# Small products of a decoder layer padded to the full 128 by 128 array of TensorE

## The chip, the cores and the metric

The kernel runs on the 8 cores of one Trainium2 chip, which has two dies of four cores (cores 0 to 3 and 4 to 7). The metric is the device time of one execution in microseconds (us), taken on the slowest core. Each core has a matrix engine (TensorE, PE in the profile, with its weight loads as PEld), a vector engine (VectorE, DVE), a scalar engine (ScalarE, ACT), a general engine (GpSimd, POOL), and a sync engine (SP) that issues DMA transfers here. Results of PE land in PSUM banks, everything else lives in SBUF; both have 128 partitions ("rows" below).

## The reference

One post-norm decoder layer on an input of 4 sequences, 512 tokens and 512 features:

- `x = layernorm(x + attention(x))`: latent attention with 16 heads. The query comes from 192 latent features (`wq_a`, a norm, `wq_b`), keys and values from 128 latent features plus 64 rotated ones.
- `x = layernorm(x + cross(x, ctx))`: cross attention with 16 heads of 32 features on a context of 64 rows, 48 of them of a main group and 16 of a second group, each with its own softmax. The projected queries and keys of every head are normalised over their 32 features, with weights and biases.
- `x = layernorm(x + experts(x))`: a gate over 8 columns that keeps 6 routed experts, and a shared expert.

All arithmetic is to the accuracy of fp32.

## The kernel before

Each core takes 256 tokens of one sequence, and all its 512 tokens for keys and values. Every fp32 operand of a large product is split into a rounded part (`_hi`) and a rest (`_lo`), and three products of them are added up in PSUM; `three` gives these steps. A product that is not split runs in plain fp32, and the trace then shows two records for each such matmul. There are three phases, each a block in which every engine runs its own list of instructions in order and waits on semaphores; nothing is planned by a scheduler, the order is written out.

**Attention** (`attention_phase`). After the projections to latents, the loop `for n in range(H): period(n)` runs over the 16 heads. In a period PE turns the probabilities of head n (L399), makes the scores of head n+1 (L385), adds the output of head n-2 (L433), makes the values of head n-1 (L423), and weighs the latents by the probabilities of head n (`weigh`, L412). In the periods n = 0, 2, 4, 6, 8 and 10 it also makes the queries of a pair of heads (`q_project`, L361); the queries of pairs 0 and 1 are made ahead of the loop. The 192 query latents do not fit 128 rows: the last 64 are held as `qaT[:, 1, :]`, with the hi part in rows 0 to 63 and the lo part in rows 64 to 127, so that one 128-row product gives both, and a second product on 64 rows (`w_lo[0:QR2]`) gives the third term. That 64-row product occurs once for each head, two to a `q_project`. In the periods 2 to 5 `project_ctx` (L456, L458) projects the context, and begins with a product on the 64 rows of `sel` and `rows`, which adds the bias. Near the end `turn_context_keys` (L466) and `project_bias` (L475) prepare the keys.

**Cross attention** (`cross_phase`). PE projects the queries in four blocks (`project_q`, L1160 with 64 rows, then L1166), sums their squares by head with a mask of 16 columns (`variance`, L1172), makes the scores in 4 blocks of 2 token tiles each (`open_scores`, L1144: three products; `end_scores`, L1198: one fp32 product on 16 rows), and turns the deviations (`turn_deviation`, L1180: 16 rows and 16 columns). DVE takes the maxima of the scores and subtracts them (`shift`, L1372 and L1376), later sums and scales the exponentials (`invert`, L1382, L1384, L1120), and takes the low parts of turned probabilities (`split_probs`, L1389) and of heads (`split_heads`, L1394). `open_outputs` (L1207, L1208) starts the output sums, the second with 64 rows. PE also runs `fill` products, whose results nobody reads.

**Experts** (`ffn_phase`). Gate and up products (L1631), down products (L1646), the gate's logits on 8 columns (L1677) and their transposes on 8 rows (L1682).

SP issues the small constants in one row in `attention_phase` (L269 to L275): `rows_raw` after POOL has cleared it (L1010), then the second weights, then `sel`, masks, context, norm weights, head mask, value mask, then the tables and the weights of the first pairs. POOL's next work after its memset is `wa_lo` (L1013).

## Time and profile before

| what | value |
|---|---|
| time before, median of 3 runs | 293.7 us (292.78 to 294.73) |
| span of the profiled execution, slowest core | 293.5 us |
| spans of the 8 cores | 286.5 to 293.5 us |
| PE busy | 263.0 us (90%), 1477 matmuls |
| PE weight loads busy | 213.4 us (73%) |
| DVE busy | 207.9 us (71%) |
| ACT busy | 166.4 us (57%) |
| POOL busy | 141.4 us (48%) |
| data moved by DMA | 28.55 MB |

The span runs from the first to the last instruction of a core; the profiled execution's own time is not listed apart from it, and its span lies 0.2 us under the median of the runs. A matmul's record overlaps the next one's, so a busy share of PE near 100% does not say that the array is full: the distance from one start to the next tells that. "PEclk" is the clock granted to PE, as a share of 2.4 GHz.

### The profile page before, as it was taken

What the parts mean: (1) busy time and instruction counts of PE and PEld (TensorE: products, weight loads), DVE (VectorE), ACT (ScalarE), POOL (GpSimd) and SP (SyncE); (2) the same over time, 40 slices, a digit from 0 to 9 for tenths busy, and PEclk for the clock granted to TensorE, in tenths of its full rate; (3) what the DMA queues carried; (4) which work ended last, traced back from release to release, by engine and by line L of the source; (5) the groups of instructions that cost most, each with busy time, mean ns of one, the idle gap of its engine ahead of it and who ended that gap; (6) DMA issues with size and microseconds to landing.
All of it is one profiled execution on the core that took longest, in us unless ns stands there. A gap on an engine that the chain in (4) does not pass through costs nothing. (4 is left out here: it accounts for less than half of the span.)

```text
span 293.5 us, 4346 instructions; the slowest of 8 cores (286.5 to 293.5 us)
## 1 busy us (share of the span) xinstructions
PE 263.0 (90%) x1477; PEld 213.4 (73%) x1477; DVE 207.9 (71%) x404; ACT 166.4 (57%) x339; POOL 141.4 (48%) x101
## 2 busy tenths in 40 slices
PE   5396878999999999999987999999889998999992
PEld 5395456787678777887775776646779978999992
DVE  0468898957677898989984443745645999984634
ACT  2157788865748686868776624324637464432332
POOL 1223248765291848775926565222322566643320
PEclk9999799999999999999999999659999999888887
DMA  5991115407236111121004066200013656552001
GB/s 96 277 302 45 46 26 187 146 16 210 73 107 189 41 70 38 73 56 52 2 1 143 2 142 186 112 2 0 0 43 129 211 200 218 160 146 71 2 0 71
DMA packets 15154, 28.55 MB, mean 97 GB/s; under 512 B 2614, under 2 KB 5366, under 8 KB 15132
## 3 DMA queue, kind: packets, MB, share of 16 engines
q1 hardware_dynamic: 15132, 28.27, 32.0%
q8 instruction: 12, 0.20, 0.3%
q14 instruction: 10, 0.08, 0.1%
HBM read 26.82 MB, written 0.52 MB: 93 GB/s over the span
## 5 line engine op out<-in xcount | busy, mean ns | idle before, releaser
L1631 PE MATMUL GU<-xT_hi,gu_hi 128*128 128x256 f32 x112 | 29.6, 294 | 2.1 <-issue 1.6
L1007 POOL TENSOR_TENSOR wvo_lo<-wvo_raw,wvo_hi 128x1280 fp32r<-128x1280 f32 x8 | 23.5, 2942 | 14.6 <-ACT wvo_hi L632 14.6
L643 ACT ACTIVATE X<-X,neg_max 128x512 f32<-128x512 f32 x32 | 21.1, 660 | 15.2 <-DVE neg_max L847 14.5
L1631 PE MATMUL GU<-xT_hi,gu_lo 128*128 128x256 f32 x112 | 29.4, 292 | 0.0
L1512 POOL TENSOR_TENSOR gu_lo<-gu_raw,gu_hi 128x1536 fp32r<-128x1536 f32 (+1 forms) x8 | 25.3, 3168 | 8.1 <-ACT gu_hi L1502 5.7
L861 DVE TENSOR_TENSOR pT_lo<-TR,pT_hi 128x512 fp32r<-128x512 f32 x32 | 21.8, 682 | 6.0 <-ACT pT_hi L650 5.8
L1631 PEld LDWEIGHTS GU<-xT_hi,gu_hi 128*128 128x128 f32 x112 | 22.8, 204 | 3.2 <-issue 2.0
L856 DVE TENSOR_SCALAR probs<-X,inv 128x512 f32<-128x512 f32 x32 | 24.0, 751 | 1.1
L233 POOL TENSOR_TENSOR q_lo<-q_rot,q_hi 128x512 fp32r<-128x512 f32 x8 | 10.2, 1277 | 27.5 <-ACT q_hi L614 27.5
L1895 POOL TENSOR_TENSOR fh_lo<-h,fh_hi 128x256 fp32r<-128x256 f32 x12 | 9.3, 772 | 29.4 <-DVE fh_hi L1779 29.4
L1631 PEld LDWEIGHTS GU<-xT_hi,gu_lo 128*128 128x128 f32 x112 | 22.9, 204 | 0.2
L847 DVE TENSOR_REDUCE neg_max<-X 128x1 f32<-128x512 f32 x32 | 21.8, 680 | 1.2 <-PE X L385 1.2
L399 PE MATMUL TR<-ident,probs 128*128 128x128 f32 x128 | 19.4, 274 | 3.3 <-DVE k_lo L835 1.3
L412 PE MATMUL M<-pT_hi,c_hi 128*128 128x256 f32 x64 | 19.2, 301 | 1.6 <-DVE pT_lo L861 1.6
L399 PEld LDWEIGHTS TR<-ident,probs 128*128 128x128 f32 x128 | 15.0, 140 | 6.9 <-issue 3.9
L1530 DVE TENSOR_TENSOR dn_lo<-dn_raw,dn_hi 128x1024 fp32r<-128x1024 f32 x8 | 18.6, 2327 | 1.8 <-ACT dn_hi L1525 1.6
L650 ACT ACTIVATE pT_hi<-TR 128x512 fp32r<-128x512 f32 x32 | 18.1, 592 | 3.1 <-PE TR L399 2.9
L1631 PE MATMUL GU<-xT_lo,gu_hi 128*128 128x256 f32 x112 | 18.8, 293 | 0.0
L412 PE MATMUL M<-pT_lo,c_hi 128*128 128x256 f32 x64 | 18.1, 282 | 0.0
L412 PE MATMUL M<-pT_hi,c_lo 128*128 128x256 f32 x64 | 18.1, 282 | 0.0
L1724 ACT ACTIVATE silu<-GU,bias 128x256 f32<-128x256 f32 x16 | 7.3, 472 | 17.6 <-PE GU L1631 17.5
L1631 PEld LDWEIGHTS GU<-xT_lo,gu_hi 128*128 128x128 f32 x112 | 16.3, 205 | 0.0
(370 smaller groups left out, 820.1 us busy)
## 6 DMA issues: line engine op xcount, KB each, us to landing
gu_raw<-in_wgu_dram SPq DMA_DIRECT2D x6, 1024.0 KB, 7.5
wvo_raw<-in_wvo_dram SPq DMA_DIRECT2D x8, 640.0 KB, 4.1
dn_raw<-in_wdn_dram SPq DMA_DIRECT2D x6, 512.0 KB, 5.3
wqk_raw<-in_wqk_dram SPq DMA_DIRECT2D x8, 320.0 KB, 6.9
stage<-in_xwkv_dram SPq DMA_DIRECT2D x2, 1024.0 KB, 6.6
stage<-in_x_dram SPq DMA_DIRECT2D x2, 512.0 KB, 10.1
stage<-in_xwq_dram SPq DMA_DIRECT2D x1, 1024.0 KB, 6.9
stage<-in_xwo_dram SPq DMA_DIRECT2D x1, 1024.0 KB, 5.0
```

The source lines that it names most:

```text
L233: engine.tensor_tensor(q_lo[:, j % 2, :, :], q_rot[:, :, :], f32(q_hi[:, j % 2, :, :]), ALU.subtract)\
L399: mm = pe.transpose(TR[t][:, k * P:(k + 1) * P], probs[:, t, k * P:(k + 1) * P], ident[:, :])
L412: mm = pe.matmul(latent, lhsT, rhs, start=k == 0 and i == 0, stop=k == TT - 1 and i == 2)
L643: act.activation(S[t][:, :], S[t][:, :], ACT.Exp, bias=neg_max[:, n % 2, t:t + 1], scale=1.0, accum_out=total[:, n % 2, t:t + 1]).then_inc ...
L650: act.activation(pT_hi[:, :, t * P:(t + 1) * P], TR[t][:, :].rearrange("p (k q) -> p k q", k=TT), ACT.Copy).then_inc(s["pT_hi_kept"], 1)
L847: dve.tensor_reduce(neg_max[:, n % 2, t:t + 1], S[t][:, :], AX.X, ALU.max, negate=True)\
L856: dve.tensor_scalar(probs[:, t, :], S[t][:, :], inv[:, n % 2, t:t + 1], None, ALU.mult)\
L861: dve.tensor_tensor(pT_lo[:, :, t * P:(t + 1) * P], TR[t][:, :].rearrange("p (k q) -> p k q", k=TT), f32(pT_hi[:, :, t * P:(t + 1) * P]), ...
L1007: pool.tensor_tensor(wvo_lo[:, j % 2, :], wvo_raw[:, j % 2, :], f32(wvo_hi[:, j % 2, :]), ALU.subtract)\
L1512: pool.tensor_tensor(gu_lo[:, k % 2, 0:POOL_D, 0:width(k)], gu_raw[:, k % 2, 0:POOL_D, 0:width(k)], f32(gu_hi[:, k % 2, 0:POOL_D, 0:width( ...
L1530: dve.tensor_tensor(dn_lo[:, k % 2, :, :], dn_raw[:, k % 2, :, :], f32(dn_hi[:, k % 2, :, :]), ALU.subtract).then_inc(s["dn_lo"], 1)
L1631: mm = pe.matmul(GU[k % 2 * HT + a][:, u * NQ:(u + 1) * NQ], lhsT, rhs, start=i == 0, stop=i == len(steps) - 1)
```

## The change

The operands and outputs of the small products are widened to 128 rows or columns, with zeros in what is added, or with rows that already hold something harmless: the second query product runs over all 128 rows of `w_lo` and `qaT_hi[:, 1, :]` (it then also adds the low by low term), the transposes of query latents, context and context keys take full tiles, the context is laid twice into 128 rows. The arrays `rows`, `sel`, `head_mask`, `bk`, `devT`, `over_scale` and `mask_b` get 128 rows or columns. POOL clears three of them ahead, and SP waits for that (`padded`) before it loads `sel` and what follows. `sel_raw` and `k_sq` share room with other arrays. The gate's products in `ffn_phase` (L1677, L1682) are not touched.

```diff
-        rows_raw = m.sb("rows_raw", [2 * LOW, D])
-        sel_raw = m.sb("sel_raw", [2 * LOW, QT + BIASES - 1, P])
+        rows_raw = m.sb("rows_raw", [P, D])
...
-        k_sq = m.sb("k_sq", [P, D])
+        sel_raw, k_sq = v_wide[:, :, :, :].rearrange("p d j c -> p (d j) c")[:, 0:QT + BIASES - 1, :], rows_raw
...
-            for dst, name in ((sel_raw[:, :, :], "sel"), (masks[:, :], "xmasks"), (ctx_in[:, :], "ctx"),
-                              (ln_wb[:, :, :], "xln_wb"), (head_mask[:, :, :], "head_mask"),
+            sp.wait_ge(s["padded"], 3)
+            for dst, name in ((sel_raw[0:2 * LOW, :, :], "sel"), (masks[:, :], "xmasks"), (ctx_in[:, :], "ctx"),
+                              (ln_wb[:, :, :], "xln_wb"), (head_mask[:, :, 0:XH], "head_mask"),
                               (vmask[:, :, :], "vmask")):
...
-                    mm = pe.transpose(LB[1][0:QR2, t * P:(t + 1) * P], qc[:, t, P:QR], ident[:, :])
+                    mm = pe.transpose(LB[1][:, t * P:(t + 1) * P], qc[:, t, P:2 * P], ident[:, :])
...
-                    steps += [(w_hi[:, r:r + DK], qaT_hi[:, 1, :]), (w_lo[0:QR2, r:r + DK], qaT_hi[0:QR2, 1, :])]
+                    steps += [(w_hi[:, r:r + DK], qaT_hi[:, 1, :]), (w_lo[:, r:r + DK], qaT_hi[:, 1, :])]
...
-                    mm = pe.transpose(M[:, k * KEYS:(k + 1) * KEYS], ctx_in[:, k * P:(k + 1) * P],
-                                      ident[0:KEYS, 0:KEYS])
+                    mm = pe.transpose(M[:, k * P:(k + 1) * P], ctx_in[:, k * P:(k + 1) * P], ident[:, :])
...
-                    mm = pe.transpose(QK[:, d * KEYS:(d + 1) * KEYS], k_sel[0:KEYS, d * P:(d + 1) * P],
-                                      ident[0:KEYS, 0:KEYS])
+                    mm = pe.transpose(QK[:, d * P:(d + 1) * P], k_sel[:, d * P:(d + 1) * P], ident[:, :])
...
-                    mm = pe.matmul(TR[1][0:XH, d * KEYS:(d + 1) * KEYS], mask_b[:, d, :], kT[:, d, :], start=True,
+                    mm = pe.matmul(TR[1][:, d * KEYS:(d + 1) * KEYS], mask_b[:, d, :], kT[:, d, :], start=True,
                                    stop=True)
...
-            for c in range(2):
-
-                op = act.activation(ctxT[:, :, c * KEYS:(c + 1) * KEYS],
-                                    M[:, 0:CT * KEYS].rearrange("p (k n) -> p k n", n=KEYS), ACT.Copy)
-            op.then_inc(s["ctx_kept"], 1)
+            act.activation(ctxT[:, :, :], M[:, 0:CT * P].rearrange("p (k n) -> p k n", n=P), ACT.Copy)\
+               .then_inc(s["ctx_kept"], 1)
...
+            dve.wait_ge(s["padded"], 2)
+            dve.tensor_scalar(mask_b[:, :, 0:XH], head_mask[:, :, 0:XH], ln_wb[:, 1, 0:1], None, ALU.mult)\
...
             pool.memset(rows_raw[:, :], 0.0).then_inc(s["rows_set"], 1)
-            pool.wait_ge(s["rows_set"], 1)
+            pool.memset(head_mask[:, :, :], 0.0).then_inc(s["padded"], 1)
+            pool.memset(mask_b[:, :, :], 0.0).then_inc(s["padded"], 1)
+            pool.memset(sel_raw[:, :, :], 0.0).then_inc(s["padded"], 1)
             pool.wait_ge(s["wa_split"], 1)
...
-        devT = m.sb("xdevT", [XH, NQ])
-        over_scale = m.sb("over_scale", [XH, XH])
+        devT = m.sb("xdevT", [P, NQ])
+        over_scale = m.sb("over_scale", [P, XH])
...
-                mm = pe.matmul(V[0][0:XH, 0:NQ], head_mask[:, d, :], sq[:, d, :], start=d == 0, stop=d == DT - 1)
+                mm = pe.matmul(V[0][:, 0:NQ], head_mask[:, d, :], sq[:, d, :], start=d == 0, stop=d == DT - 1)
...
-            act.activation(devT[:, :], V[0][0:XH, 0:NQ], ACT.Sqrt, bias=eps[0:XH, 0:1], scale=1.0 / HD)\
+            act.activation(devT[:, :], V[0][:, 0:NQ], ACT.Sqrt, bias=eps[:, 0:1], scale=1.0 / HD)\
...
-                "rows": m.sb("rows", [2 * LOW, D], F32R), "sel": m.sb("sel", [2 * LOW, QT + BIASES - 1, P], F32R),
-                "ln_wb": m.sb("xln_wb", [P, 2, 3]), "head_mask": m.sb("head_mask", [P, DT, XH]),
-                "bk": m.sb("xbk", [XH, DT, P // HD, KEYS])}
+                "rows": m.sb("rows", [P, D], F32R), "sel": m.sb("sel", [P, QT + BIASES - 1, P], F32R),
+                "ln_wb": m.sb("xln_wb", [P, 2, 3]), "head_mask": m.sb("head_mask", [P, DT, P]),
+                "bk": m.sb("xbk", [P, DT, P // HD, KEYS])}
...
-               "in_ctx_dram": np.ascontiguousarray(context[b]),
+               "in_ctx_dram": np.ascontiguousarray(np.concatenate([context[b], context[b]])),
```

## Rows read from the trace of the kernel before

**Rows 1.** The page's parts 1 and 2: PE's line, and its clock in 40 slices.
```profile
PE 263.0 (90%) x1477; PEld 213.4 (73%) x1477; DVE 207.9 (71%) x404; ACT 166.4 (57%) x339; POOL 141.4 (48%) x101
PEclk9999799999999999999999999659999999888887
```

**Rows 2.** Spans and mean granted clock of the cores: the slowest and the fastest.
```profile
core 0: 293.5 us, clock 0.939
...
core 3: 286.5 us, clock 0.960
```

**Rows 3.** Busy times by window, core 0; each window from one `weigh` to the next.
```profile
core 0: us, PE busy (x) PEld busy (x) DVE busy (x) ACT busy (x) POOL busy (x), PEclk, DMA share, GB/s
71.05:81.01 9.96, 9.69 (x52) 7.07 (x50) 6.75 (x13) 7.97 (x17) 1.84 (x2) 1.00 0.39 130
...
118.69:126.42 7.73, 7.55 (x47) 6.30 (x46) 7.56 (x16) 6.96 (x17) 4.69 (x5) 1.00 0.02 5
132.68:138.94 6.26, 5.86 (x37) 4.93 (x36) 6.12 (x13) 5.49 (x14) 3.24 (x3) 1.00 0.06 25
```

**Rows 4.** PE in order of time around a 64-row product: start, length, operation, rows*columns.
```profile
61.95 0.28 PE L361 MATMUL QK<-qaT_hi,wqk_hi 128*128 128x256 f32 x1
62.16 0.38 PE L361 MATMUL QK<-qaT_hi,wqk_lo 64*128 64x256 f32 x1
62.48 0.38 PE L412 MATMUL M<-pT_hi,c_hi 128*128 128x256 f32 x1
62.70 0.28 PE L412 MATMUL M<-pT_lo,c_hi 128*128 128x256 f32 x1
```

**Rows 5.** Groups of PE by shape: the two largest of the small products.
```profile
L1198 PE MATMUL X<-xbk,xdevT 16*128 16x256 f32 x16 | 7.6, 568 | 0.0
L361 PE MATMUL QK<-qaT_hi,wqk_lo 64*128 64x256 f32 x16 | 6.1, 380 | 0.0
```

**Rows 6.** PE in order of time in the scores: starts of four token tiles.
```profile
183.93 0.39 PE L1144 MATMUL X<-kb_hi,xqT_hi 128*128 128x256 f32 x1
...
185.10 0.58 PE L1144 MATMUL X<-kb_hi,xqT_hi 128*128 128x256 f32 x1
...
187.19 0.58 PE L1144 MATMUL X<-kb_hi,xqT_hi 128*128 128x256 f32 x1
...
189.28 0.58 PE L1144 MATMUL X<-kb_hi,xqT_hi 128*128 128x256 f32 x1
```

**Rows 7.** Busy times by window in the scores, core 0, with the granted clock.
```profile
190.00:195.00 5.00, 5.00 (x14) 2.96 (x13) 2.51 (x8) 0.00 (x0) 1.54 (x3) 0.50 0.01 3
```

**Rows 8.** Busy times by window, core 0: queries to first maxima, then to the last split.
```profile
169.92:182.62 12.70, 12.70 (x77) 9.55 (x77) 5.05 (x11) 4.94 (x11) 8.58 (x3) 1.00 0.68 163
182.62:210.18 27.56, 26.05 (x96) 16.35 (x96) 16.77 (x46) 10.58 (x30) 6.16 (x12) 0.75 0.11 43
```

**Rows 9.** DVE in order of time in the second window of rows 8, with its waits.
```profile
182.62 0.76 DVE L1372 TENSOR_REDUCE mx<-X 128x8 f32<-128x384 f32 x2 [3.07 <-PE X L1198]
...
196.19 0.69 DVE L1389 TENSOR_TENSOR xpT_lo<-xQ,xpT_hi 128x512 fp32r<-128x512 f32 x1 [3.61 <-ACT xpT_hi L1311]
...
209.76 0.42 DVE L1394 TENSOR_TENSOR xqT_lo<-xV,xqT_hi 128x256 fp32r<-128x256 f32 x1 [1.15 <-ACT xqT_hi L1316]
```

**Rows 10.** PE in order of time at the end of the gate's 8-column products.
```profile
220.84 0.28 PE L1677 MATMUL X<-xT_hi,wg_lo 128*8 128x256 f32 x1
220.96 0.28 PE L1631 MATMUL GU<-xT_hi,gu_hi 128*128 128x256 f32 x1
```

**Rows 11.** POOL and the DMA queue of SP at the start.
```profile
1.95 0.52 POOL L1010 MEMSET rows_raw<- 64x512 f32 x1 [0.47 <-POOLq L1910]
11.27 2.09 POOL L1013 TENSOR_TENSOR xwq_lo<-qc,xwq_hi 128x384 fp32r<-128x384 f32 x1 [8.81 <-DVE xwq_hi L927]
...
7.94 0.72 SPq L274 DMA_DIRECT2D sel_raw<-in_sel_dram  x1
```

**Rows 12.** Busy times of core 0 in a window of the experts, with the granted clock.
```profile
250.00:255.00 5.00, 5.00 (x31) 4.60 (x31) 4.93 (x9) 2.98 (x2) 3.32 (x3) 0.81 0.58 155
```

**Rows 13.** PE in order of time after the key bias products.
```profile
163.79 0.50 PE L433 MATMUL Y<-wvo_hi,o_hi 128*128 128x512 f32 x1 [0.38 <-DVE o_lo L871]
```

More of the change, by code:

```diff
@@ L128, in attention_phase @@
         x_in, xwkv = stage, stage[:, :, :].rearrange("p (k j) n -> p k j n", k=CT)
-        rows_raw = m.sb("rows_raw", [2 * LOW, D])
-        sel_raw = m.sb("sel_raw", [2 * LOW, QT + BIASES - 1, P])
+        rows_raw = m.sb("rows_raw", [P, D])
         masks = m.sb("xmasks", [P, 2])
-        ctx_in = m.sb("ctx_in", [KEYS, CD])
+        ctx_in = m.sb("ctx_in", [P, CD])
         ctxT = m.sb("ctxT", [P, CT, P])
@@ L138, in attention_phase @@
         kT_hi, kT_lo = m.split("xkT", [P, DT, KEYS])
-        mask_b = m.sb("xmask_b", [P, DT, XH])
-        row_head = m.sb("row_head", [XH, P // HD])
+        mask_b = m.sb("xmask_b", [P, DT, P])
+        row_head = m.sb("row_head", [P, P // HD])
         v_wide = m.sb("v_wide", [P, DT, 2, P])
-        k_sq = m.sb("k_sq", [P, D])
+        sel_raw, k_sq = v_wide[:, :, :, :].rearrange("p d j c -> p (d j) c")[:, 0:QT + BIASES - 1, :], rows_raw
         mean = m.sb("mean", [P, DT * XH])
@@ L206, in attention_phase @@
             "moments", "sd_done", "rows_set", "rows_loaded", "context_loaded", "centred",
-            "rows_kept", "small_made", "turned_ctx", "ctx_kept", "stage_loaded", "kv_done", "kv_masked", "kv_joined", "kv_parts", "k_scaled", "turned_k",
+            "padded", "rows_kept", "small_made", "turned_ctx", "ctx_kept", "stage_loaded", "kv_done", "kv_masked", "kv_joined", "kv_parts", "k_scaled", "turned_k",
             "k_squared", "xwq_hi_kept", "xwq_lo_kept")}
@@ L714, in keep_context_keys @@
                     op = act.activation(kT[:, :, o:e],
-                                        QK[:, 0:DT * KEYS].rearrange("p (d k) -> p d k", k=KEYS)[:, :, o:e],
+                                        QK[:, 0:DT * P].rearrange("p (d k) -> p d k", k=P)[:, :, o:e],
                                         ACT.Identity, bias=ln_wb[:, 1, g:g + 1], scale=ln_wb[:, 0, g:g + 1])
@@ L726, in keep_bias @@
                     act.activation(bk[:, :, h, :],
-                                   TR[1][0:XH, 0:DT * KEYS].rearrange("h (d k) -> h d k", k=KEYS), ACT.Copy,
+                                   TR[1][:, 0:DT * KEYS].rearrange("h (d k) -> h d k", k=KEYS), ACT.Copy,
                                    scale=row_head[:, h:h + 1])
@@ L962, in _ @@
             dve.wait_ge(s["context_loaded"], 96)
-            dve.tensor_scalar(mask_b[:, :, :], head_mask[:, :, :], ln_wb[:, 1, 0:1], None, ALU.mult)\
+            dve.wait_ge(s["padded"], 2)
+            dve.tensor_scalar(mask_b[:, :, 0:XH], head_mask[:, :, 0:XH], ln_wb[:, 1, 0:1], None, ALU.mult)\
                .then_inc(s["small_made"], 1)
-            dve.tensor_reduce(row_head[:, :], ident[0:XH, 0:XH].rearrange("p (d h) -> p h d", d=DT), AX.X, ALU.add)\
+            dve.tensor_reduce(row_head[:, :], ident[:, 0:XH].rearrange("p (d h) -> p h d", d=DT), AX.X, ALU.add)\
                .then_inc(s["small_made"], 1)
@@ L1399, in _ @@
                 dve.memset(eps[:, i:i + 1], value).then_inc(s["set"], 1)
-            dve.tensor_scalar(over_scale[:, :], ident[0:XH, 0:XH], 1.0 / X_SCALE, None, ALU.mult).then_inc(s["set"], 1)
+            dve.tensor_scalar(over_scale[:, :], ident[:, 0:XH], 1.0 / X_SCALE, None, ALU.mult).then_inc(s["set"], 1)
             dve.wait_ge(kept["xwo_loaded"], 16)
```

## The prediction

> **What bounds the kernel now.** I read the page's busy shares first: PE is busy for 90% of the span, more than any other engine, but its clock line shows two places under full speed, one around slices 26 and 27 and one in the last third [rows 1]. The spans of the cores come next: core 0 is the slowest at 293.5 us, core 3 the fastest at 286.5 [rows 2], and nothing of the change differs between cores, so I work on core 0. The profiled span stands 0.2 us under the median of 293.7, and I carry that over.
>
> Then the windows from one `weigh` to the next. In period 4 PE is busy 9.69 of 9.96 us and DVE 6.75: PE bounds it. In period 10 PE and DVE stand at 7.55 and 7.56 of 7.73: both bound it. In period 12, without a query product, DVE has 6.12 of 6.26 [rows 3]. So time taken from PE is worth itself in the early periods and little in the late ones.
>
> Last, the starts of single matmuls, since busy shares hide what a small product costs. Full products of 256 columns follow each other at 0.12 us. Around a 64-row one the starts are 61.95, 62.16, 62.48 and 62.70: 0.75 us for three steps that take 0.35 at 0.12 each [rows 4]. The reader is to see that the neighbours pay, not the small product's length: **a trip from full size to small and back costs 0.40 us**, 0.20 at each change of size. In the scores a token tile takes 185.10 - 183.93 = 1.17 us at full clock, where its three split products (0.35) and one fp32 product of 256 columns (0.43) need 0.78: again 0.39 over. From 185.10 on a tile takes 2.09 us [rows 6], and the granted clock is 0.50, the 1.2 GHz level, with PE shown as busy throughout [rows 7]. At half clock the same content is 1.49 us, so a trip costs 0.60 there.
>
> **The change, part by part.** *Attention loop.* Each `q_project` holds two 64-row products, 16 in all [rows 5]; six of its eight calls lie in the loop, in periods 0 to 10 even. `project_ctx` adds one in each of the periods 2 to 5. That is 16 trips, 6.4 us of PE. What reaches the path, period by period: period 0, where DVE is nearly full from the startup, 0.1; periods 2 and 4 three trips each, 1.2 and 1.2; periods 3 and 5 one each, 0.4 and 0.4; period 6 two, 0.8; period 8, where DVE is about to bound, 0.4; period 10, 7.73 against 7.56 of DVE, 0.15 [rows 3]. The sum is **4.6 us**; the bounds are 6.4 (all of PE's trips) and half of my value, 2.3, if a wait of DVE or ACT follows close in every period.
>
> *Startup.* Two calls of `q_project`, the latents' transposes and the context's: ScalarE, which loads a table there, and the rotation are later than PE, so I take 0; the bounds are a gain of 1.6 (four trips) and a loss of 0.3. POOL's three new memsets are priced by the one of 512 columns, 0.52 us: 512, 512 and 896 columns make 1.9 us, from 2.5 to 4.4. POOL's next work starts at 11.27 after a wait of 8.81, and SP reaches `sel` at 7.94 [rows 11], so the wait for `padded` is already met: 0. If that cover were gone, everything SP issues behind it would come 1.9 us later. The head mask goes into strided pieces; nothing needs it before the late startup: 0. The context copy of ScalarE becomes one instruction instead of two, off the path: 0. Its other widened operations keep their columns, and take the same time.
>
> *End of the attention.* The key transposes lose a trip (0.40) and stream 128 columns instead of 64, four times 0.055: 0.2 us gained. The bias products' trip is hidden, since the output product behind them starts at 163.79 after waiting for the low values of DVE [rows 13]: 0. Its heavier weight loads are hidden by the same wait.
>
> *Queries to first maxima, 12.70 us, PE busy throughout* [rows 8]. Three of the four 64-row products of `project_q`, the two groups of `variance`, the first two `end_scores` and the turned deviations: twelve changes of size at 0.20 give **2.4 us**. One doubt stands in the trace: the gate's 8-column products are followed by a full one at 0.12 us, 220.84 to 220.96 [rows 10], so narrow columns alone need not cost; without them it is 1.8.
>
> *First maxima to last split, 27.56 us.* DVE waits in it, 3.61 us at 196.19 [rows 9], for ScalarE and through it for PE at half clock. There are two savings: the changes of size go, and **the clock may hold**. Before it fell at 185.1 PE ran the first scores, where the 16-row products and the changes around them took most of the time. Afterwards every product there has 128 rows and they stand close. I take it that the clock holds. PE's content from there to the last split is then about 15.8 us (opens 1.8, ends 2.6, fills 0.65, transposes 1.7, the output's opening 2.1, attending 2.8, outputs 4.1), less than DVE's 16.77 [rows 8]. DVE becomes the bound, with what it must still wait for: two turns through PE and ScalarE at the end (1.15 the last [rows 9], the other like it, 2.1 together) and some 0.2 at handovers: 19.1. The gain is **8.5 us**. The bounds are 10.8 (DVE with no wait) and 3.6, below.
>
> Before and after, the products are the same in number and in streamed columns but for the transposes. The Trainium skill, page "TensorEngine Tiling (Array Packing)", section Theoretical Speedup, says that a product with a contraction of 64 or less can run up to 2 times as fast in row tiles, which speaks against padding. The gain there is that of tiles running side by side, which the starts of the 64-row product do not show [rows 4]; by that rule, at half the 0.12 us for each of the 16 in `q_project`, the sum would lose an estimated 1.0 us.
>
> *Sum*: 4.6 + 0.2 + 2.4 + 8.5 = 15.7 us. 293.5 - 15.7 = 277.8 for the span, **278.0 us** for the median. The experts' phase is untouched.
>
> **The rivals.**
> *The clock falls all the same*, because PE is shown as busy before it falls and yet it does [rows 7]. Then the last term shrinks to the 11 changes of size between 185.1 and 199, at 0.30 each: 3.3, and 0.3 for the later two, 3.6 in all. Sum 10.8, time 282.9. For it: nothing in the padding adds busy time. Against: the loop's windows have as much or less PE in them [rows 3] at full clock, and the one thing that sets the scores apart is the small rows. The Trainium skill, "TensorE: Matmul & The Clock Gate", Part 1, says the gate follows how busy the engine has been; by that rule alone this rival would come true.
>
> *DVE follows close* in the loop: 2.3 in place of 4.6, time 280.3. For it: the 7.56 of period 10; against: period 4 [rows 3].
>
> *The limiter comes early, and the kernel is slower.* Core 0 has a granted clock of 0.81 in the experts [rows 12] from about 246 us on. Denser full-array work could bring it earlier. Its price is 1/0.81 - 1 = 0.23 us for each us that PE bounds. It decides once it starts some 80 us earlier, when 0.23 x 80 = 18.4 eats the gain and 1% more. From the start of the loop at 47.6 it would be (246 - 16 - 47.6) x 0.23 x 0.9 = 38: 316 us. Against: the loop is already dense on all eight cores, and holds 1.00 [rows 3]. The skill's same page names a limiter at 13/16 of the clock that follows the current drawn by dense work on a die; the level agrees with 0.81.
>
> *The change does not do what it says*: the gaps belong to something else than size, and stay. 293.7. Against: fp32 and transposed full products show no gap beside split ones, only small ones do.
>
> **How the numbers follow.** Forecast 0.66, with its own range of 274 to 282; the clock falls 0.15; DVE follows close 0.11; no effect 0.04; limiter 0.04. The range of 273 to 285.5 takes in the first three with the bounds of the loop (6.4 instead of 4.6, and some startup below; 2.3 with the fallen clock above leaves out the rest). About 1%, or 2.9 us, is what can be told from no change here. Faster 0.92, same 0.04, slower 0.04.
>
> **What would show it.** Three-step distances of 0.35 in place of 0.75 around L361; period 4 at 8.8 us, period 10 at 7.6; token tiles of 0.78 us in the scores, the clock at 1.00 from 170 to 205, and DVE with hardly a wait there; the first maxima 2.4 us earlier against the phase's start, the last split 10.9. A clock of 0.50 in the scores, waits of DVE before the turning in each even period, or 0.81 in the loop would each make one step wrong. If PE's gaps are gone and the span has moved by less than 8 us, the bound was misread.

## The result and the profile after

The changed kernel takes **280.7 us** (median of 4 executions, 279.2 to 281.6) where the kernel before takes 294.2 beside it (293.7 in the three shown ahead). The ratio is 0.956, 95% interval 0.950 to 0.962, some 13 us less. Executions in which the cores of one die were held at a lower clock are left out of all ratios and of the times given with the experiments; the medians of 280.7 and 294.2 still hold one each, of 281.6 and of 313.6 us. A second measurement of the changed kernel, made later, gives 0.955 (0.952 to 0.958).

The page of the slowest core, parts 1 and 2, against [rows 1]: PE is busy for less of a shorter span, and its clock line has lost the dip of the scores; what is left under full speed stands in the startup, at slices 11 and 12 (69 to 83 us) and at slice 23 (the end of the attention).

```profile
PE 244.1 (88%) x1477; PEld 208.4 (75%) x1477; DVE 209.6 (75%) x404; ACT 166.3 (60%) x338; POOL 143.5 (52%) x104
PEclk9999799999689999999999899999999999999999
```

Spans and mean granted clocks of the cores, against [rows 2]:

```profile
core 0: 274.6 us, clock 0.978
...
core 3: 278.1 us, clock 0.973
...
core 7: 274.0 us, clock 0.977
```

The slowest core is now core 3, which was the fastest: core 0 won 18.9 us, core 3 only 8.4. Cut at marks that both traces have, these are the parts (us):

| stretch | core 0 before, after | core 3 before, after | forecast gain |
|---|---|---|---|
| start to first `weigh` | 47.6, 46.5 | 45.2, 44.4 | 0 |
| first to last `weigh` | 110.9, 108.1 | 110.5, 112.7 | 4.6 |
| last `weigh` to queries | 11.4, 11.4 | 11.4, 12.5 | 0.2 |
| queries to first maxima | 12.70, 10.37 | 12.70, 10.38 | 2.4 |
| first maxima to last split | 27.56, 19.11 | 27.58, 19.10 | 8.5 |
| last split to experts | 6.46, 6.46 | 6.47, 6.46 | 0 |
| experts to VectorE's last instruction | 74.0, 69.7 | 69.7, 69.7 | 0 |

Behind the last row the result is stored, 2.9 us in every span.

**The scores went as forecast.** Busy times by window, core 0 of the changed kernel, against [rows 8] (columns as in [rows 3]):

```profile
166.10:176.47 10.37, 10.37 (x77) 10.02 (x77) 5.00 (x11) 4.95 (x11) 7.68 (x3) 1.00 0.65 203
176.47:195.58 19.11, 17.17 (x96) 13.32 (x96) 16.50 (x46) 10.60 (x30) 7.08 (x13) 1.00 0.16 59
```

The granted clock is 1.00 in both, and DVE has work for 16.50 of the 19.11 us. Token tiles follow each other at 0.79 us (177.20 to 177.99; 1.17 and then 2.09 in [rows 6]); the closing product has 128 rows:

```profile
177.20 0.47 PE L1142 MATMUL X<-kb_hi,xqT_hi 128*128 128x256 f32 x1
...
177.74 0.60 PE L1196 MATMUL X<-xbk,xdevT 128*128 128x256 f32 x2
177.99 0.47 PE L1142 MATMUL X<-kb_hi,xqT_hi 128*128 128x256 f32 x1
```

Of DVE's waits [rows 9] two turns through PE and ScalarE at the end are left, 2.11 us together; the 3.61 is gone:

```profile
192.99 0.69 DVE L1387 TENSOR_TENSOR xpT_lo<-xQ,xpT_hi 128x512 fp32r<-128x512 f32 x1 [0.97 <-ACT xpT_hi L1309]
...
195.16 0.42 DVE L1392 TENSOR_TENSOR xqT_lo<-xV,xqT_hi 128x256 fp32r<-128x256 f32 x1 [1.14 <-ACT xqT_hi L1314]
```

**The loop did not.** PE's gaps are gone; PE in order of time around a low product of the query latents, against [rows 4], with three steps in 0.35 us:

```profile
59.49 0.28 PE L361 MATMUL QK<-qaT_hi,wqk_hi 128*128 128x256 f32 x1
59.61 0.28 PE L361 MATMUL QK<-qaT_hi,wqk_lo 128*128 128x256 f32 x1
59.73 0.28 PE L361 MATMUL QK<-qaT_hi,wqk_hi 128*128 128x256 f32 x1
59.84 0.28 PE L361 MATMUL QK<-qaT_lo,wqk_hi 128*128 128x256 f32 x1
```

But period 4, the window of [rows 3] that was forecast at 8.8 us, takes 9.9 on core 0 and 14.5 on core 3. SP's transfer queue and PE in order of time, core 3: the second half of the context weights, and the context product that waits for it.

```profile
64.04 0.39 SPq L292 DMA_DIRECT2D stage<-in_xwkv_dram  x1
...
72.86 0.79 PE L455 MATMUL QK<-rows,sel 128*128 128x512 f32 x1 [2.73 <-DMA stage<-in_xwkv_dram]
```

The same on core 0:

```profile
66.16 0.38 SPq L292 DMA_DIRECT2D stage<-in_xwkv_dram  x1
...
73.31 0.50 PE L455 MATMUL QK<-rows,sel 128*128 128x512 f32 x1 [1.06 <-DMA stage<-in_xwkv_dram]
```

The product has had everything else for 2.73 us (core 3) and 1.06 us (core 0). In the kernel before, core 0 waited 0.27 us. Its lines show the load of the output weights (`wvo_raw`) too, which SP issues ahead of this one:

```profile
65.66 0.58 SPq L249 DMA_DIRECT2D wvo_raw<-in_wvo_dram  x1
68.81 0.39 SPq L292 DMA_DIRECT2D stage<-in_xwkv_dram  x1
...
75.17 0.49 PE L456 MATMUL QK<-rows,sel 64*128 64x512 f32 x1 [0.27 <-DMA stage<-in_xwkv_dram]
```

In the changed kernel it is issued at 63.98 on core 0:

```profile
63.98 0.58 SPq L248 DMA_DIRECT2D wvo_raw<-in_wvo_dram  x1
```

After the wait the clock falls on core 3; windows of 2 us:

```profile
70.00:72.00 2.00, 0.14 (x1) 0.00 (x0) 1.79 (x3) 1.65 (x4) 0.74 (x1) 1.00 0.27 90
72.00:74.00 2.00, 1.14 (x2) 0.83 (x3) 1.51 (x4) 0.31 (x2) 0.53 (x1) 0.53 0.04 16
74.00:76.00 2.00, 2.00 (x3) 0.67 (x2) 0.00 (x0) 0.00 (x0) 0.00 (x0) 0.50 0.03 8
```

The standstill (0.14 of 2.00 us busy) is followed by a clock of 0.50, the 1.2 GHz level, at which the products behind it take about twice as long. So it is on four cores (waits of 2.35 to 2.87 us, period 4 12.8 to 14.5 us); the other four wait 0.96 to 1.18 us, keep 1.00, and take 9.8 to 10.0.

**What the span hid.** In the experts, core 0 has 1.00 where [rows 12] showed 0.81:

```profile
250.00:255.00 5.00, 5.00 (x33) 4.46 (x32) 3.13 (x7) 2.02 (x3) 2.78 (x3) 1.00 0.32 105
```

The phase takes 69.7 us at 1.00 and took 74.0 and 73.9 on cores 0 and 1 before. Nothing ties that 4.3 us to the padding: the other six cores had 69.7 to 69.9 before as well, and among the executions of the changed kernel there are some with cores at a mean clock of 0.94 to 0.96.

### The profile page after: what moved, and what is told of

It is laid out like the page before. It is cut to its first block and busy times, and to the rows that moved or that the text cites. A ratio compares the mean times of both kernels' runs of the same rounds, so it can differ in the third digit from the quotient of the medians.

```text
span 278.1 us, 4348 instructions; the slowest of 8 cores (274.0 to 278.1 us)
## 1 busy us (share of the span) xinstructions
PE 244.1 (88%) x1477; PEld 208.4 (75%) x1477; DVE 209.6 (75%) x404; ACT 166.3 (60%) x338; POOL 143.5 (52%) x104
## 5 line engine op out<-in xcount | busy, mean ns | idle before, releaser
L1629 PE MATMUL GU<-xT_hi,gu_hi 128*128 128x256 f32 x112 | 28.2, 285 | 2.1 <-issue 1.6
L1510 POOL TENSOR_TENSOR gu_lo<-gu_raw,gu_hi 128x1536 fp32r<-128x1536 f32 (+1 forms) x8 | 25.4, 3179 | 7.2 <-ACT gu_hi L1500 5.7
L1629 PE MATMUL GU<-xT_hi,gu_lo 128*128 128x256 f32 x112 | 28.0, 282 | 0.0
L1629 PEld LDWEIGHTS GU<-xT_hi,gu_hi 128*128 128x128 f32 x112 | 21.4, 191 | 3.2 <-issue 2.0
L1629 PEld LDWEIGHTS GU<-xT_hi,gu_lo 128*128 128x128 f32 x112 | 21.4, 191 | 0.2
L412 PE MATMUL M<-pT_hi,c_hi 128*128 128x256 f32 x64 | 19.1, 298 | 2.2 <-DVE pT_lo L856 2.2
L1528 DVE TENSOR_TENSOR dn_lo<-dn_raw,dn_hi 128x1024 fp32r<-128x1024 f32 x8 | 19.8, 2471 | 1.5 <-ACT dn_hi L1523 1.3
L1629 PE MATMUL GU<-xT_lo,gu_hi 128*128 128x256 f32 x112 | 18.0, 283 | 0.0
L433 PE MATMUL Y<-wvo_hi,o_hi 128*128 128x512 f32 x32 | 15.6, 487 | 0.1
```

The source lines that it names most:

```text
L412: mm = pe.matmul(latent, lhsT, rhs, start=k == 0 and i == 0, stop=k == TT - 1 and i == 2)
L1510: pool.tensor_tensor(gu_lo[:, k % 2, 0:POOL_D, 0:width(k)], gu_raw[:, k % 2, 0:POOL_D, 0:width(k)], f32(gu_hi[:, k % 2, 0:POOL_D, 0:width( ...
L1528: dve.tensor_tensor(dn_lo[:, k % 2, :, :], dn_raw[:, k % 2, :, :], f32(dn_hi[:, k % 2, :, :]), ALU.subtract).then_inc(s["dn_lo"], 1)
L1629: mm = pe.matmul(GU[k % 2 * HT + a][:, u * NQ:(u + 1) * NQ], lhsT, rhs, start=i == 0, stop=i == len(steps) - 1)
```

## The experiments

All of them are edits of the changed kernel, except one that is an edit of the kernel before. Profiles are of one execution with eight cores each; "period k" is the window from one `weigh` to the next as in [rows 3].

**1. The late load moved a period ahead.** The first context product reads only one half of each piece, so the place of the third product's weights is free earlier:

```diff
+                if j == 3:
+                    sp.wait_ge(s["kv_done"], 1)
+                    sp.dma_start(xwkv[:, :, 0, :], wkv[:, :, 2, :]).then_inc(s["stage_loaded"], 16)
                 swap(j)
                 load_vo(j)
                 if j == 3:
                     sp.wait_ge(s["kv_done"], 2)
-                    sp.dma_start(xwkv, wkv[:, :, 2:4, :]).then_inc(s["stage_loaded"], 16)
+                    sp.dma_start(xwkv[:, :, 1, :], wkv[:, :, 3, :]).then_inc(s["last_half"], 16)
...
+                if j == 3:
+                    pe.wait_ge(s["last_half"], 16)
```

> The changed kernel with one thing moved: the second half of the context weights (1 MB, one load that waits for the second context product) is loaded in two pieces of 512 KB, the first as soon as the first context product has read its place, a period earlier, the second where the whole load stood. Theory (the loop gained less than forecast because TensorE reaches the third context product before this load lands, and on the slower-loading cores its clock falls after that wait): the waits of 1.0 to 2.9 us ahead of the third context product vanish, the fourth period is 8.8 us on every core (after the change 9.8 to 14.5), the loop from first to last weighing 107.0 us on every core (108.1 to 112.7), the slowest core's span about 273.5 and the time 275 (280.7 before this edit). Rival 1 (the transfers only swap places: the early piece collides with the loads of the output weights, or the fourth product now waits for the late piece): the wait turns up ahead of another product, the loop stays at 108 to 112 us, the time 280. Rival 2 (the half clock on four cores has nothing to do with the wait): period four still shows 12.8 to 14.5 us on some cores, with a clock of 0.50, the time 278 to 280.

Period 4 takes 8.6 us on all eight cores, and PE is busy throughout; windows of core 0:

```profile
67.25:75.82 8.57, 8.57 (x51) 7.01 (x50) 6.74 (x13) 7.19 (x16) 1.60 (x2) 1.00 0.28 83
```

Against the 9.96 of [rows 3] that is a gain of 1.39 (forecast: 1.2). The loop takes 106.8 us on six cores. On two it takes 108.3 and 108.4, since there period 1 has 6.4 us in place of 4.9, and five cores have 12.4 to 12.6 us from the last weighing to the queries in place of 11.4. Both are again half clock after a wait: the theory for period 4 is shown, its claim of 107.0 on every core is not. Spans are 272.9 to 278.0 us, and the slowest was expected at 273.5. The slowest core, 7, had 74.7 us in the experts, so the slowest span does not show the gain. Executions take 277.0 to 279.9 us: the expected 275 missed, and they lie nearer to rival 1's 280, but its mechanism is refuted.

**2. The load ahead of it moved instead.** The output weights of pair 3 are asked for after the context weights:

```diff
                 swap(j)
-                load_vo(j)
                 if j == 3:
                     sp.wait_ge(s["kv_done"], 2)
                     sp.dma_start(xwkv, wkv[:, :, 2:4, :]).then_inc(s["stage_loaded"], 16)
+                load_vo(j)
```

> The changed kernel with one load moved: the output weights of pair 3 are asked for behind the second half of the context weights, not ahead of it. Theory (that half lands later against TensorE because it shares the transfer engines with the output weights, which were issued 3.15 us ahead of it before the change and 2.2 us ahead after it): its transfer takes 6.3 us or less on every core (7.0 to 8.9 in the changed kernel), TensorE waits for it 0.3 us at most, period four is 8.6 to 9.0 us and no core shows 0.50 there. Rival (the transfers of the other cores, or the load of the query weights behind it, take the share): 7 us and more on some cores, waits of 1 us and more, period four 9.8 us and above.

Times from issue to landing, core 4 and then core 6:

```profile
stage<-in_xwkv_dram SPq DMA_DIRECT2D x1, 1024.0 KB, 5.7
```

```profile
stage<-in_xwkv_dram SPq DMA_DIRECT2D x1, 1024.0 KB, 8.6
```

Half a confirmation. Over the cores the transfer takes 5.7 to 8.6 us, in the middle 6.7 (7.0 to 8.9 in the changed kernel, in the middle 7.8); core 4 alone is within the theory's 6.3 us, has no wait and a period 4 of 8.5 us; core 6 waits 2.56 us and has 12.9. The order of SP's loads is one part. How far the output weights are issued ahead of this load goes with its length over the other profiles too: 3.15 us ahead (the kernel before, experiment 6) the transfer takes 6.5 us in the middle of 16 cores, 5.3 to 7.0; some 2.7 ahead (experiment 4) 7.4, 6.2 to 8.5; 2.2 ahead (the changed kernel twice, experiments 3 and 5) 7.6 in the middle of 48 cores, 6.3 to 9.3. It is not the whole: all cores run the same program, so the spread from core to core points at something outside the core, which no run isolates. In the changed kernel's own profile the transfers of cores 0 to 7 take 7.1, 8.4, 7.2, 8.8, 7.2, 8.5, 8.9 and 7.0 us: one short and one long in each pair. The Trainium skill, "HBM Reference", Specifications (TRN2), says that two cores share the bandwidth of one memory domain. That profile agrees as far as the pattern goes, but the second profile of the same kernel does not repeat it (7.0, 7.1, 7.3, 7.3, 7.9, 7.6, 7.6 and 7.1 us), and no run here had one core of a pair silent.

**3. The wait filled, the load left late.**

```diff
-                pe.wait_ge(s["stage_loaded"], 16 * (j // 2 + 1))
...
+                if j == 2:
+                    for _ in range(WAIT_FILL):
+                        pe.matmul(QK[:, NQ:2 * NQ], c_hi[:, 0, :], cT_hi[:, 0:NQ], start=True, stop=True)
+                pe.wait_ge(s["stage_loaded"], 16 * (j // 2 + 1))
```

`WAIT_FILL` is 20.

> The changed kernel with 20 products of 256 columns, 2.4 us of work that nobody reads, put ahead of TensorE's wait for the second half of the context weights; the load is as late as ever. Theory (the clock falls on some cores because TensorE stands still for 1.9 us or more): period four is 9.8 to 11.6 us according to how late the load lands, with a granted clock of 1.00 throughout on every core, none at 12.4 to 14.5 us. Rival (it falls for another reason, such as the dense periods before): some cores still show 0.50 after the wait and 12.4 us or more.

The granted clock is 1.00 from 65 to 85 us on all eight cores, and period 4 is 11.0 us on seven (8.6 and the 2.4 of the fill) and 11.9 on core 1 (expected: at most 11.6). There the transfer took 9.1 us, longer than any in the changed kernel, and PE still waited:

```profile
71.00 2.56 PE L456 MATMUL QK<-cT_hi,c_hi 128*128 128x256 f32 x20
...
74.22 0.50 PE L458 MATMUL QK<-rows,sel 128*128 128x512 f32 x1 [0.66 <-DMA stage<-in_xwkv_dram]
```

Its window behind that product:

```profile
73.00:78.00 5.00, 4.34 (x19) 2.88 (x18) 1.54 (x4) 1.03 (x3) 0.58 (x1) 1.00 0.09 34
```

Without the fill the wait would have been its transfer time less 6.1 us, as in the other profiles: some 3.0 us on core 1, and 0.2 to 1.7 us on the other seven. Waits up to 1.76 us left the clock at 1.00 elsewhere too (last section), so core 1 alone puts the theory to the test here. It speaks for it: the load as late as ever, the dense periods ahead, and no fall. Experiment 1 (no wait and no fall on eight cores) and the fills of experiment 7 say the same. A late load costs twice: 1 to 2.9 us of waiting, and on the four cores that waited longest another 1.7 to 3.2 us at half clock.

**4. The loop's low products back on 64 rows, apart and together.** First as before the change:

```diff
-                    steps += [..., (w_lo[:, r:r + DK], qaT_hi[:, 1, :])]
+                    steps += [..., (w_lo[0:QR2, r:r + DK], qaT_hi[0:QR2, 1, :])]
```

> The changed kernel with the second low product of the query projection back on 64 rows, 16 products, 12 of them in the loop; all else stays padded. Theory (each trip costs TensorE 0.40 us, and in the periods that TensorE bounds this reaches the path): starts around L361 again 0.75 us for three steps, periods 2, 4, 6 and 8 each longer by 0.6 to 0.8 us, the loop 108.1 + 2.5 to 3.5 = 110.6 to 111.6 us on core 0, though up to 1 us less in the fourth period, where the load that TensorE waits for hides it; the scores untouched (10.4 and 19.1 us). Rival (the trips are hidden behind VectorE and the late load, and the loop gained for another reason, the context products): the loop stays within 0.7 us of 108.1 on core 0.

PE in order of time, core 0: 0.21 us into the small product, 0.31 out of it and 0.22 to the one after, 0.74 for three steps.

```profile
58.00 0.28 PE L361 MATMUL QK<-qaT_hi,wqk_hi 128*128 128x256 f32 x1
58.21 0.38 PE L361 MATMUL QK<-qaT_hi,wqk_lo 64*128 64x256 f32 x1
58.52 0.38 PE L361 MATMUL QK<-qaT_hi,wqk_hi 128*128 128x256 f32 x1
58.74 0.28 PE L361 MATMUL QK<-qaT_lo,wqk_hi 128*128 128x256 f32 x1
```

The loop takes 110.7 us on core 0, 2.6 more than the changed kernel's 108.1; period 4 (10.8 against 9.9) holds 1.0 of it and depends on the load, so 1.6 to 2.6 belongs to 12 trips that cost PE 4.8. The rest of the periods tell why it is not more: 2, 6, 8, 9 and 10 are longer by 0.7 or 0.8 each, but 5, 7 and 11 shorter by 0.7 each. Theory and rival both held in part.

Then the two small products of a call side by side, by turning the order of the second group:

```diff
+                    if e:
+                        steps = steps[-1:] + steps[:-1]
```

> The changed kernel with the second low products of the query projection on 64 rows again, as in the run before with them, but the two of a call one right behind the other. Theory (the cost is at the change of size, 0.20 us each way): one trip a call in place of two, 0.40 us of TensorE less in each even period than with the two apart; periods 2, 4, 6, 8 and 10 each stand about half way between that run (9.6, 10.2, 7.5, 7.8, 7.7 us) and the padded kernel (8.9, 9.8, 6.9, 7.2, 6.9). Rival (each small product costs 0.40 us by itself): the periods are those of that run.

```profile
58.71 0.28 PE L363 MATMUL QK<-qaT_hi,wqk_hi 128*128 128x256 f32 x1
58.92 0.50 PE L363 MATMUL QK<-qaT_hi,wqk_lo 64*128 64x256 f32 x2
59.35 0.38 PE L363 MATMUL QK<-qaT_hi,wqk_hi 128*128 128x256 f32 x1
59.57 0.28 PE L363 MATMUL QK<-qaT_lo,wqk_hi 128*128 128x256 f32 x1
```

Four steps with two small products among them (58.71 to 59.57) take 0.86 us, where four at 0.12 take 0.47: 0.39 over, the price of one trip. Periods 2, 6, 8 and 10 (4 hangs on the load) are 9.3, 7.2, 7.5 and 7.5 us, between 9.6, 7.5, 7.8, 7.7 with the two apart and 8.9, 6.9, 7.2, 6.9 padded. **The price is at the change of size, not in the small product.**

**5. The scores: rows of the 8 closing products.** On 16, 64 and 96 rows, all else padded:

```diff
-                mm = pe.matmul(scores_bank(d, t), devT[:, t * P:(t + 1) * P],
-                               bk[:, d, :, :].rearrange("g h k -> g (h k)"), start=False, stop=True)
+                mm = pe.matmul(scores_bank(d, t), devT[0:XH, t * P:(t + 1) * P],
+                               bk[0:XH, d, :, :].rearrange("g h k -> g (h k)"), start=False, stop=True)
```

`XH` is 16; the other two runs have 64 and 96 in its place.

> The changed kernel with the 8 closing products of the scores back on 16 rows (deviations and key bias), all else padded. Theory (these products bring the granted clock to 0.50): the clock falls at about the third token tile, token tiles take 1.17 and then 2.1 us, queries to first maxima 11.2 (10.4 and two trips at 0.40), first maxima to last split 26 to 27.5 us in place of 19.1, the time 288 to 290. Rival (the trips alone cost, the clock holds): tiles of 1.17 us throughout at a granted clock of 1.00, first maxima to last split 20 to 21 us, the time 282 to 283.

The clock falls on every core, and first maxima to last split takes 25.4 us on five cores, 26.9 on two and 28.5 on one (theory: 26 to 27.5). Windows of core 3, one of the best: the stretch, and 5 us in it.

```profile
176.18:201.60 25.42, 23.93 (x97) 16.11 (x98) 16.76 (x46) 10.59 (x30) 6.50 (x13) 0.80 0.05 20
180.00:185.00 5.00, 5.00 (x14) 2.87 (x13) 4.33 (x15) 1.37 (x5) 2.15 (x4) 0.50 0.00 0
```

Queries to first maxima take 10.96 us, not 11.2: the two trips there cost 0.29 each. An execution took 289.1 us, as the theory said.

> The same with these 8 products on 64 rows instead of 16: a size with the same trips (0.40 us each), but four times the rows at work. If the changes of size and the standstill around them bring the clock down: as with 16 rows, a granted clock of 0.50 and 26 to 27.5 us from first maxima to last split. If it is how few rows are at work: the clock stays 1.00, tiles of 1.17 us, and 20 to 21 us. In both cases queries to first maxima 11.2 us.

Both outcomes occur. The same stretch on core 0, and then on core 1:

```profile
176.84:197.67 20.83, 19.33 (x97) 13.50 (x98) 16.67 (x46) 10.59 (x30) 6.52 (x13) 1.00 0.05 17
```

```profile
179.11:206.02 26.91, 25.43 (x97) 16.94 (x98) 16.76 (x46) 10.59 (x30) 6.49 (x13) 0.75 0.12 46
185.00:190.00 5.00, 5.00 (x14) 3.03 (x14) 3.91 (x11) 0.47 (x2) 2.29 (x5) 0.50 0.00 0
```

Six cores keep 1.00 and take 20.8 us; cores 1 and 4 fall to 0.50 and take 26.9. The program is the same on all of them, and so are the distances between the starts of the products until the clock falls. The trips alone therefore cost 20.8 - 19.1 = 1.7 us, and the clock another 6.1. With 16 rows the clock fell on all eight cores, with 64 on two; how much is due to the rows and how much to the gaps was not separated.

> The changed kernel with the 8 closing products of the scores on 96 rows. If the size is taken in steps, and 96 rows count as full: token tiles 0.78 us, the clock 1.00, 10.4 and 19.1 us as with 128 rows. If every size under 128 costs a trip, as 64 does: queries to first maxima 10.96, first maxima to last split 20.8 us, or 26.9 where the clock falls.

```profile
177.96 0.60 PE L1196 MATMUL X<-xbk,xdevT 96*128 96x256 f32 x2
178.21 0.47 PE L1142 MATMUL X<-kb_hi,xqT_hi 128*128 128x256 f32 x1
...
178.75 0.60 PE L1196 MATMUL X<-xbk,xdevT 96*128 96x256 f32 x2
```

Tiles of 0.79 us, 10.38 and 19.11 us, a clock of 1.00 on all cores: 96 rows are as good as 128. What matters is on which side of a size class the product lies.

**6. This part alone, in the kernel before.** `bk` and `devT` get 128 rows that POOL clears; the loop, the variance, the turned deviations and the row products stay small.

```diff
+            pool.memset(bk[:, :, :, :], 0.0).then_inc(s["bk_set"], 1)
...
+            pool.memset(devT[:, :], 0.0).then_inc(s["dev_set"], 1)
...
+                mm = pe.matmul(scores_bank(d, t), devT[:, t * P:(t + 1) * P],
+                               bk[:, d, :, :].rearrange("g h k -> g (h k)"), start=False, stop=True)
```

> The kernel before the change, with one part of it alone: the 8 closing products of the scores on 128 rows, for which the deviations and the key bias get 128 rows that POOL clears ahead; variance, turned deviations, row products and the whole loop stay as before. Theory (these 8 products bring the clock down and hold most of the gain in the scores): queries to first maxima 12.1 us (12.70 less two trips of 0.29), the granted clock 1.00, first maxima to last split 19.1 to 19.6 us on all cores (27.56 before), the loop 110.9 as before, the time 8.5 to 9 us under the kernel before, ratio 0.970. Rival (the other small products near by, the turned deviations and the variance, are enough to bring the clock down): 0.50 still shows, 25 to 27 us, ratio 0.99 to 1.00.

```profile
166.78:178.89 12.11, 12.11 (x75) 9.31 (x75) 5.05 (x11) 4.95 (x11) 8.60 (x4) 1.00 0.76 213
178.89:198.40 19.51, 18.03 (x97) 13.52 (x98) 16.59 (x46) 10.60 (x30) 6.43 (x13) 1.00 0.09 34
```

All eight cores take 19.5 us at a clock of 1.00, and the loop 110.5 to 111.5. Two executions take 283.0 and 284.0 us, where the kernel before takes 292.7 to 295.2. By the stretches, 0.58 and 8.05 us are gained, 8.6 of the 10.8 that the whole change gives in the scores, from 8 of its products.

**7. Both kernels beaten.** Experiment 1's load, and fills in the two waits after which the clock fell there:

```diff
+            def fill_wait(bank, n):
+                for _ in range(n):
+                    pe.matmul(bank[:, NQ:2 * NQ], c_hi[:, 0, :], cT_hi[:, 0:NQ], start=True, stop=True)
...
+                if n == 0:
+                    pe.wait_ge(s["ctx_kept"], 1)
+                    fill_wait(M, WEIGH_FILL)
                 pe.wait_ge(s["pT_lo_kept"], QT * (n + 1))
...
+                if n == H - 1:
+                    fill_wait(QK, LAST_FILL)
                 if n:
                     values(n - 1)
```

`WEIGH_FILL` is 9, `LAST_FILL` 11.

> The changed kernel with the early first piece of the second half of the context weights, and with products whose result nobody reads put into two waits of TensorE on VectorE: 9 of 256 columns ahead of the first weighing (a wait of 1.5 us) and 11 in the last period ahead of the values (a wait of 1.7 us). Theory (a standstill of TensorE of 1.5 us or more is what brings its clock down for some us on some cores): no core shows 6.4 us for the first period (4.9 instead) nor 12.5 us from the last weighing to the queries (11.4 instead); the loop is 106.8 us on all cores, the slowest span 1 to 2.5 us shorter than with the early piece alone, the time 276 against 278 to 280. Rival (the clock there falls by chance, whatever TensorE does): both slow values still show on some cores, and the time is that with the early piece alone; the fills could even add 0.1 us where they are longer than the wait.

Windows around the first weighing, core 6 of experiment 1 and then of this one:

```profile
44.00:49.00 5.00, 4.05 (x19) 3.91 (x20) 3.70 (x8) 3.33 (x8) 4.63 (x3) 0.66 0.41 125
```

```profile
44.00:49.00 5.00, 4.54 (x34) 3.98 (x33) 4.86 (x10) 4.03 (x9) 4.37 (x3) 1.00 0.49 144
```

No core shows the long first period or the long stretch from the last weighing to the queries, in this profile or in the second one of this kernel: 106.8 or 106.9 us of loop and 11.4 behind it on all 16. In the twelve other profiles, without these fills, 21 of 96 cores show the first and 29 the second. Two executions took 276.7 and 276.9 us, those of the changed kernel on the same chip 277.6 to 279.0.

> The changed kernel itself, once more, beside the others on one chip: 280 to 282 us where no core is held at a lower clock, period four between 9.8 and 14.5 us from core to core.

The changed kernel took 278.6 us in the middle of five executions, 1.4 to 3.4 less than expected. In its profile the waits for the load were 1.90 us at most, period 4 was 9.8 to 10.7 us, and no core fell to half clock in it (one did in period 1, and five behind the last weighing). How late the load lands differs from one execution to the next, and with it up to 4.4 us of period 4 on one core (14.5 and 10.1 on core 3).

> The kernel with the early piece and the two fills once more, since few of its first timed executions were undisturbed ones. Theory: 276.5 to 277.5 us where no core is held down, a ratio of 0.945 to 0.950 to the kernel before (the padded kernel alone: 0.955), and in the profiled run no first period or tail at half clock on any core. Rival (the gain over the padded kernel is chance): a ratio of 0.955 and more.

275.97 us is the median of five executions (274.8 to 276.8), ratio **0.942** (0.937 to 0.947), against 0.955 and 0.956 for the changed kernel. It beats both kernels, by more than the theory's 0.945 to 0.950, and the changed one by about 1% (276.0 against 278.6 us on the same chip). This pair of runs does not tell how much each of its two parts gives.

## Why the prediction was right, and where it was not

**Queries to first maxima** (forecast 2.4, measured 2.33). Twelve changes at 0.20 came out right as a sum. The value of 1.8 under the doubt on narrow columns is excluded, and the trace shows why: the last group of `variance`, on all 128 rows but 16 columns, takes 1.40 us from its start to the next product in the kernel before (178.18 to 179.58) and 1.11 us on 128 columns (172.81 to 173.92), though the gate's 8 columns [rows 10] cost nothing. The 0.20 is a mean: the two trips of the closing products in this stretch cost 0.29 us each (experiments 5 and 6).

**First maxima to last split** (forecast 27.56 to 19.1, measured 19.11). Both savings were real: the clock holds, and DVE becomes the bound with the waits that were listed. The experiments split the 8.45: 1.7 for the trips of the closing products (19.11 to 20.83, with 64 rows), 6.1 for the clock (to 26.9), and 0.65 for the rest, of which the turned deviations and what else was left small hold 0.4 at full clock (19.5 with the closing products alone padded). This was the step that decided the case, and its rival, the clock falling all the same, was the likeliest one. The Trainium skill, "TensorE: Matmul & The Clock Gate", Part 1, says that the gate follows how busy PE has been. Read by the busy share that the profile shows, that rule gives no reason for a difference between the two kernels, and so 282.9 us; the measured windows decide against this reading. Before the change PE is shown as busy for 12.70 of 12.70 us [rows 8] and its clock falls 2.5 us later; after it PE is shown as busy for 10.37 of 10.37 us and the clock stays at 1.00. Shown busy is not the same as working.

**The loop** (forecast 4.6, measured 2.8 on core 0 and a loss of 2.2 on core 3). This is the step that failed, in its largest terms, the 1.2 us of period 4 above all. Its gaps did go, but the sum took the period as bound by PE alone, and never asked when the load of the second half would land. That load is asked for only when the second context product is done. Before, PE had done everything ahead of the product that needs it 6.1 us later, and the transfer took 6.3, so the wait was 0.27 us and looked like nothing: it was a limit just met. After the change the interval is still 6.1 us on every core, since no padded product lies in it; what grew is the transfer, to 7.0 to 8.9 us. The padding acts on it through the load of the output weights, which is now issued 2.2 us ahead of it and not 3.15; experiment 2 bears this out in part. Where 1.2 stood, period 4 gave 0.1 on core 0 and cost 4.9 on core 3. Without the wait (experiment 1) the loop gives **4.1** of the 4.6.

The other half us is, as it seems, the "close behind" of DVE that stood among the rivals, in another place than it was looked for. Periods 2, 3, 6 and 8 give 1.05, 0.5, 0.7 and 0.7, near the forecast; 9 and 10 give 0.7 and 0.8, where 0 and 0.15 stood; but 5, for which 0.4 stood, and 7 and 11 are longer by 0.45, 0.7 and 0.7. Windows of periods 7 and 10, core 0 of the changed kernel:

```profile
94.16:101.69 7.53, 6.36 (x41) 5.21 (x39) 7.40 (x14) 3.91 (x9) 6.91 (x4) 1.00 0.27 74
114.98:121.92 6.94, 6.80 (x46) 6.07 (x46) 6.77 (x15) 6.17 (x15) 5.76 (x5) 1.00 0.21 84
```

In period 7 DVE has 7.40 of 7.53 us. So a window in which PE and DVE are both full is not one that gains nothing. Some of the work there had waited since a period before, as it seems (no run shows it alone): what is saved in one period is partly paid in another. The sum over the loop was nearer than its terms.

**Startup** (forecast 0). The first weighing is earlier on most cores, but it lies between 44 and 48.5 us in all kernels, with the landing of the input; this is not told apart from 0.

**End of the attention** (forecast 0.2). Nothing was gained on core 0: from the first key transpose to the second output product it is 0.70 us in both kernels (160.49 to 161.19, 156.64 to 157.34), so the longer stream, as it seems, costs what the trip had cost. Core 3 has 1.1 us more, at half clock behind a standstill of PE, which a fill takes away (experiment 7); two other cores had the same before, so it is no effect of the change.

**The span as a base.** 293.5 us was core 0's span with 4.3 us of limiter in it, and nothing of that was in the sum. It vanished in the profiled execution after and made core 0's gain look larger, 18.9 us, than all terms together. Core 3, undisturbed, had 286.5. That the slowest spans are 15.4 us apart (293.5 and 278.1), near the forecast 15.7, is luck in this part: the vanished 4.3 us stand in for what the loop did not give. What the change did is 10.8 us in the scores on these two cores, and in the loop between a gain of 2.8 on core 0 and a loss of 2.2 on core 3. Beside this, the executed time is 1.8 us over the slowest span (279.9 and 278.1), where the prediction had carried over 0.2.

So 278.0 was forecast and 280.7 came out: the loop is short of its term by 1.8 us at best and 6.8 us at worst, and the slowest core is one of the worst. Bound, range and sign held. Of the rivals, the limiter did not come earlier: all cores of the profile have 1.00 from 165 to 205 us.

## What to carry to other kernels

On an engine that is shown as busy, look at the distances between the starts of instructions: each change between small and full products cost 0.20 us here, the clock could fall on top of that, padding the rows to 96 or 128 takes the cost away, and placing two small products side by side halves it. Before a gain is credited to a period, list what is just on time in it, a load that ends 0.3 us late above all, and ask which transfers the change moves closer together: it can be later next, and its wait can be paid for a second time, by half clock. Cores differ by luck, so take apart the span of one core before it is used as a base, and judge a change by stretches that all cores share.

## What the runs showed of the hardware

- **Size classes.** 16 and 64 rows cost the trip, 96 and 128 do not, and two small products in a row cost one trip. 16 columns on 128 rows (`variance`) cost 0.3 us on the way out, the gate's 8 columns nothing. The Trainium skill, "TensorEngine Tiling (Array Packing)", Key Properties, says that a change of the tiling mode drains the engine. The trace agrees, and gives the price: 0.20 us a change as a mean; at 256 columns 0.21 into the small size, 0.31 out of it and 0.22 to the next, start to start, in place of 0.12. No run here put small products on different parts of the array at once.
- **Half clock without idle time.** With 64 rows the same instructions at the same distances left the clock at 1.00 on six cores and it fell to 0.50 on two; with 16 rows it fell on all eight, and the stretch then takes one of a few lengths, 25.4, 26.9 or 28.5 us.
- **Half clock after a wait.** The wait for the context load can be followed over 80 cores of ten profiles (left out are those of experiments 1, 3 and 7, where the wait is gone or filled). Behind the 60 waits from none to 1.76 us the clock stayed at 1.00, behind 18 of the 20 from 1.85 to 3.20 us it fell to 0.50. It is not the length of the wait alone: ahead of the first period it fell on some cores behind 1.0 us (the kernel before) or 1.5 us, and at the loop's end behind 1.7 us.
- **One die, two clocks.** Before the change cores 0 and 1 had 0.81 in the experts while cores 2 and 3 of the same die had 1.00 and finished the phase as fast as those of the other die, 4.3 us sooner.
